# Layer 3's experts in slots of 256 rows for the first 24 row tiles, with a new order of steps

## The diff under test

The first window's slots hold 256 rows of one expert instead of 128, so it has 24 + 7 = 31 slots instead of 55 (62 blocks of 128 rows instead of 55); the last window keeps 23 slots of 128. A wide slot loads its weights once, its rows and results move as two 128-row blocks in one DMA, turning takes four transposes, up four matmuls of 256 columns, and down two pairs of 256 columns. Buffers for rows, turned rows, hidden values and results double in size; their numbers stay (6 for weights, 4 for rows, 3 for the others). They take part of a region that the attention held alone. The table of times is set anew. The diff, without the times of the attention steps:

```diff
-        self.xs_d = [... for i, n in enumerate((55, 23))]
+        self.xs_d = [... for i, n in enumerate((62, 23))]
...
 WINDOWS = ((0, 24), (24, 32))
-SLOTS = [2 * (hi - lo) + 7 for lo, hi in WINDOWS]
+WIDTH = (2, 1)
+SLOTS = [2 * (hi - lo) // n + 7 for (lo, hi), n in zip(WINDOWS, WIDTH)]
...
+def rows_of(table, w, j):
+    n = 128 * WIDTH[w]
+    return table[n * j:n * j + n, :].rearrange("(k p) c -> p k c", p=128)
...
-        self.WS, self.XS, self.XST = w.many(6, 1028), w.many(4, D), w.many(3, 2, 128)
-        self.HT, self.YS, self.Y2 = w.many(3, 2, 128), w.many(3, D), w.many(3, 2, D)
+        self.WS, self.XS, self.XST = w.many(6, 1028), w.many(4, 2, D), w.many(3, 2, 256)
+        self.HT, self.YS, self.Y2 = w.many(3, 2, 256), w.many(3, 2, D), w.many(3, 2, D)
...
-            sp.e.dma_start(self.XS[k % 4], c.xs_d[w][128 * j:128 * j + 128, :])...
+            sp.e.dma_start(self.XS[k % 4][:, 0:WIDTH[w], :], rows_of(c.xs_d[w], w, j))...
...
-            sp.e.dma_start(self.ys_d[w][128 * j:128 * j + 128, :], self.YS[k % 3])...
+            sp.e.dma_start(rows_of(self.ys_d[w], w, j), self.YS[k % 3][:, 0:WIDTH[w], :])...
...
+            nr = 128 * WIDTH[w]
             for cc in range(2):
-                i = tr(self.M2["ex", k][:, 128 * cc:128 * cc + 128], self.XS[k % 4][:, 128 * cc:128 * cc + 128], c.idf[:])
+                for n in range(WIDTH[w]):
+                    i = tr(self.M2["ex", k][:, nr * cc + 128 * n:nr * cc + 128 * n + 128],
+                           self.XS[k % 4][:, n, 128 * cc:128 * cc + 128], c.idf[:])
...
-                    i = mm(self.M2["eu", k][:, 128 * hc:128 * hc + 128], ws[:, lo:lo + 128], self.XST[k % 3][:, cc, :],
+                    i = mm(self.M2["eu", k][:, nr * hc:nr * hc + nr], ws[:, lo:lo + 128], self.XST[k % 3][:, cc, 0:nr],
...
-            for hc in range(2):
-                i = mm(self.M2["ey", k][:, 0:256], self.HT[k % 3][:, hc, :], ...)
+            for n in range(WIDTH[w]):
+                for hc in range(2):
+                    i = mm(self.M2["ey", k][:, 256 * n:256 * n + 256], self.HT[k % 3][:, hc, 128 * n:128 * n + 128], ...)
...
-PLAN, GATHER, START, PACE = (130.4, 172.4), (276.5, 492.2), (173.9, 270.1), (1.72, 3.37)
-SPREAD = (137.6, 193.3)
+PLAN, GATHER, START, PACE = (129.81, 254.15), (305.42, 488.24), (227.89, 291.78), (2.006, 3.801)
+SPREAD = (144.84, 213.68)
...
 pe
-           "m.pre": 29, "m.gate": 31.3, "m.weigh": 44.7, "m.up": 40.8, "m.down": 60.5,
-           "e.plan": 0.2, "e.turn": -2.3, "e.up": 2.8, "e.down": 5.6},
+           "m.pre": 30.41, "m.gate": 33.29, "m.weigh": 46.85, "m.up": 42.99, "m.down": 75.02,
+           "e.plan": -0.81, "e.turn": 0.28, "e.up": 5.99, "e.down": 8.81},
 dve
-           "e.plan": 1.7, "e.turn": -4.3, "e.down": 4.3, "e.add": 5.1},
+           "e.plan": 1.21, "e.turn": -5.37, "e.down": 2.69, "e.add": 0.33},
 pool
-             "e.dispatch": 3.3, "e.gather": 4.6},
+             "e.dispatch": -3.99, "e.gather": -14.06},
 sp
-           "e.weights": -4.8, "e.rows": -8.6, "e.store": 5.8, "e.add": 32.9},
+           "e.weights": -3.56, "e.rows": -8.22, "e.store": 13.83, "e.add": 53.65},
...
-        w = Carve(c.W, c.RA, c.RC)
+        w = Carve(c.W, c.RA, c.RC, c.RB[:, 2048:])
-        self.attn = Layer3Attention(c, w, Carve(c.RB))
+        self.attn = Layer3Attention(c, w, Carve(c.RB[:, 0:2048]))
```

More of the change, by code:

```diff
@@ L184, in __init__ @@
         self.cv = a["ctxT"].rearrange("(k p) n -> p k n", p=128)
-        self.xs_d = [nc.dram_tensor(f"expert_in{i}", (n * 128, D), F32).ap() for i, n in enumerate((55, 23))]
+        self.xs_d = [nc.dram_tensor(f"expert_in{i}", (n * 128, D), F32).ap() for i, n in enumerate((62, 23))]
         self.mask_d = nc.dram_tensor("mask_terms", (B, S), BF16).ap()
@@ L2361, in __init__ @@
         most, slots = max(tiles), max(SLOTS)
-        self.ys_d = [c.nc.dram_tensor(f"expert_out{i}", (n * 128, D), F32).ap() for i, n in enumerate(SLOTS)]
+        self.ys_d = [c.nc.dram_tensor(f"expert_out{i}", (n * 128 * k, D), F32).ap()
+                     for i, (n, k) in enumerate(zip(SLOTS, WIDTH))]
         self.TRI, self.ONE = w(128, dt=BF16), w(128, dt=BF16)
@@ L2407, in rows @@
             sp.wait_ge(sig("e_xTp"), k - 3)
-            sp.e.dma_start(self.XS[k % 4], c.xs_d[w][128 * j:128 * j + 128, :]).then_inc(sig(f"e_xs{k % 4}"), 16)
+            sp.e.dma_start(self.XS[k % 4][:, 0:WIDTH[w], :], rows_of(c.xs_d[w], w, j)).then_inc(sig(f"e_xs{k % 4}"), 16)
         def store(w, j):
@@ L2412, in store @@
             sp.wait_ge(sig("e_y"), k + 1)
-            sp.e.dma_start(self.ys_d[w][128 * j:128 * j + 128, :], self.YS[k % 3]).then_inc(sig(f"e_st{k % 3}"), 16)
+            sp.e.dma_start(rows_of(self.ys_d[w], w, j), self.YS[k % 3][:, 0:WIDTH[w], :]).then_inc(sig(f"e_st{k % 3}"), 16)
         def add(n):
@@ L2485, in plan @@
             done(v.e.tensor_reduce(n, TT, AX.X, ALU.add))
-            done(ts(u, n, 1.0 / 128, 127.0 / 256, ALU.mult, ALU.add))
+            rows = 128 * WIDTH[w]
+            done(ts(u, n, 1.0 / rows, (rows - 1) / (2.0 * rows), ALU.mult, ALU.add))
             done(ts(u, u, MAGIC, None, ALU.add))
@@ L2490, in plan @@
             done(tt(off, E, u, ALU.subtract))
-            done(ts(off, off, 128.0, 1.0, ALU.mult, ALU.add))
+            done(ts(off, off, float(rows), 1.0, ALU.mult, ALU.add))
             done(tt(off, off, S[:, :, nt - 1], ALU.subtract))
@@ L2520, in turn @@
             v.wait_ge(sig("e_xTp"), k + 1)
-            v.e.tensor_copy(self.XST[k % 3].rearrange("p c n -> p (c n)"), self.M2["ex", k][:, 0:256]).then_inc(sig("e_xT"), 1)
+            nr = 128 * WIDTH[w]
+            v.e.tensor_copy(self.XST[k % 3][:, :, 0:nr], self.M2["ex", k][:, 0:2 * nr].rearrange("p (c n) -> p c n", c=2)
+                            ).then_inc(sig("e_xT"), 1)
         def down(w, j):
@@ L2527, in down @@
             v.wait_ge(sig("e_dp"), k + 1)
-            v.e.tensor_copy(self.YS[k % 3], self.M2["ey", k][:, 0:256]).then_inc(sig("e_y"), 1)
+            v.e.tensor_copy(self.YS[k % 3].rearrange("p k n -> p (k n)")[:, 0:256 * WIDTH[w]],
+                            self.M2["ey", k][:, 0:256 * WIDTH[w]]).then_inc(sig("e_y"), 1)
         def add(k):
@@ L2549, in up @@
             for hc in range(2):
-                s.e.activation(self.HT[k % 3][:, hc, :], self.M2["eu", k][:, 128 * hc:128 * hc + 128], ACT.Silu,
+                s.e.activation(self.HT[k % 3][:, hc, 0:nr], self.M2["eu", k][:, nr * hc:nr * hc + nr], ACT.Silu,
                                bias=self.WS[k % 6][:, 1024 + hc:1025 + hc]).then_inc(sig("e_h"), 1)
@@ L2579, in up @@
             k = BEFORE[w] + j
-            ws = self.WS[k % 6]
+            ws, nr = self.WS[k % 6], 128 * WIDTH[w]
             for freed in self.M2.before(("eu", k)):
@@ L2596, in down @@
             p.wait_ge(sig("e_h"), 2 * k + 2)
-            for hc in range(2):
-                i = mm(self.M2["ey", k][:, 0:256], self.HT[k % 3][:, hc, :],
-                       self.WS[k % 6][:, 512 + 256 * hc:768 + 256 * hc], start=(hc == 0), stop=(hc == 1))
+            for n in range(WIDTH[w]):
+                for hc in range(2):
+                    i = mm(self.M2["ey", k][:, 256 * n:256 * n + 256], self.HT[k % 3][:, hc, 128 * n:128 * n + 128],
+                           self.WS[k % 6][:, 512 + 256 * hc:768 + 256 * hc], start=(hc == 0), stop=(hc == 1))
@@ L2600, in down @@
             i.then_inc(sig("e_dp"), 1)
         return {"e.plan": plan, "e.turn": turn, "e.up": up, "e.down": down}
-PLAN, GATHER, START, PACE = (130.4, 172.4), (276.5, 492.2), (173.9, 270.1), (1.72, 3.37)
-SPREAD = (137.6, 193.3)
+PLAN, GATHER, START, PACE = (129.81, 254.15), (305.42, 488.24), (227.89, 291.78), (2.006, 3.801)
+SPREAD = (144.84, 213.68)
 TIMES3 = {
-    "pe": {"late": 0, "g.fold": -82.7, "g.x": -6, "g.project": -0.4, "g.scores": 2.9, "g.turn": 6.4, "g.pv": 8.4,
-           "m.pre": 29, "m.gate": 31.3, "m.weigh": 44.7, "m.up": 40.8, "m.down": 60.5,
-           "e.plan": 0.2, "e.turn": -2.3, "e.up": 2.8, "e.down": 5.6},
[L2611 to L2615, removed]
-            "e.plan": 1.7, "e.turn": -4.3, "e.down": 4.3, "e.add": 5.1},
-    "pool": {"g.pv": 18.1,
-             "e.dispatch": 3.3, "e.gather": 4.6},
@@ new lines @@
+    "pe": {"late": 0, "g.fold": -21.65, "g.x": -13.85, "g.project": 0.79, "g.scores": 2.46, "g.turn": 6.29,
+           "g.pv": 7.51,
+           "m.pre": 30.41, "m.gate": 33.29, "m.weigh": 46.85, "m.up": 42.99, "m.down": 75.02,
+           "e.plan": -0.81, "e.turn": 0.28, "e.up": 5.99, "e.down": 8.81},
+    "act": {"late": 0, "g.fold": -60.01, "g.x": -15.3, "g.project": -1.5, "g.scores": 1.57, "g.turn": 3.61,
+            "m.pre": 28.7, "m.gate": 33.47, "m.weigh": 43.79, "m.up": 58.63,
+            "e.up": 40.54},
@@ L2619 @@
+    "dve": {"late": 0, "g.norm": -18.65, "g.project": 0.87, "g.scores": 4.35, "g.inverse": 6.21, "g.pv": 9.57,
+            "m.norm": 30.75, "m.gate": 34.72, "m.choose": 36.26, "m.weigh": 37.76, "m.down": 78.32,
```

(7 more changed lines are left out.)

## What the kernel has to compute

```python
def _L3_ffn_ref(x, gate_w, up_w, up_b, down_w, down_b, sh_up_w, sh_up_b, sh_down_w, sh_down_b):
    D_MODEL, HIDDEN, NUM_EXPERTS, TOP_K = 256, 256, 8, 2
    b, s, d = x.shape
    xf = x.reshape(-1, d)
    shared = silu(x @ sh_up_w + sh_up_b) @ sh_down_w + sh_down_b
    scores = softmax(xf @ gate_w.T, axis=-1)
    topk_w, topk_i = top_k(scores, TOP_K)
    topk_w = topk_w / (topk_w.sum(axis=-1, keepdims=True) + 1e-20)
    comb = (one_hot(topk_i, NUM_EXPERTS) * topk_w[..., None]).sum(axis=1)
    h = silu(einsum('nd,edh->neh', xf, up_w) + up_b)
    ye = einsum('neh,ehd->ned', h, down_w) + down_b
    return einsum('ned,ne->nd', ye, comb).reshape(b, s, d) + shared

x = x + _L3_xattn_ref(_layernorm(x), ctx_1024, ctx_1024, ...)   # causal
x = x + _L3_ffn_ref(_layernorm(x), ...)
```

## The kernel as it stood

| | |
|---|---|
| median of 3 runs | 3428.29 us (3427.11 to 3438.89) |
| the profiled execution: time, span | 3430.02 us, 3427.9 us |
| TensorE busy | 3067.7 us (89%) |
| VectorE busy | 2673.9 us (78%) |
| ScalarE busy | 2378.7 us (69%) |
| GpSimd busy | 2027.2 us (59%) |
| weights of one slot | 514.0 KB per load, 78 loads |
| rows of one slot | 128.0 KB per load, 78 loads |
| result of one slot | 128.0 KB per store, 78 stores |

### One profiled run, no edit

How to read it: one execution, slowest core, us unless ns; L and a number is a source line. 1 busy time by engine, 2 the same in 40 slices (tenths; PEclk the granted TensorE clock), 3 DMA queues, 4 the chain that set the end, 5 groups by cost and what they waited for, 6 DMA issues and landing times.

```text
span 3427.9 us, 64611 instructions
## 1 busy us (share of the span) xinstructions
PE 3067.7 (89%) x19421; PEld 2143.8 (63%) x19421; DVE 2673.9 (78%) x9949; ACT 2378.7 (69%) x7314; POOL 2027.2 (59%) x4023
## 2 busy tenths in 40 slices
PE   8999946967789999999999999999999998798784
PEld 5666624535556666666676676676666665675673
DVE  5666655639999999999999999999999853455334
ACT  6777711108889999999999999999999865332221
POOL 5666602437767777777777777777777633105206
PEclk9999967988889999999999999999999999899898
DMA  3220042450000000000000000000000000101898
GB/s 122 88 75 20 7 164 64 115 158 25 7 7 4 4 7 4 4 7 5 4 7 4 4 8 4 4 8 4 7 5 1 5 4 1 44 19 65 294 325 285
DMA packets 117200, 170.92 MB, mean 50 GB/s; under 512 B 11347, under 2 KB 95468, under 8 KB 116716
## 3 DMA queue, kind: packets, MB, share of 16 engines
q1 hardware_dynamic: 104438, 141.62, 12.5%
q0 software_dynamic: 12288, 25.18, 2.7%
q10 hardware_dynamic: 128, 0.00, 0.0%
HBM read 119.44 MB, written 45.75 MB: 48 GB/s over the span
## 4 chain that ended last, share of the span: by engine, by line
DVE 46%; PE 22%; issue 5%; ACT 5%; DMA 4%; POOL 4%; SPq 1%; POOLq 0%; DVEq 0%; ACTq 0%
DVE s_W L1317 9%; DVE s_W L1321 7%; DVE s_W L1303 5%; DVE s_W L1299 4%; DVE s_W L1308 4%; DVE s_W L1334 3%; PE ps L1492 2%; DVE s_st L197 2%; PE ps L1513 2%; PE ps L1523 2%; PE ps L864 1%; PE ps L1470 1%; PE ps L1504 1%; DVE s_W L232 1%; PE ps L1472 1%
## 5 line engine op out<-in xcount | busy, mean ns | idle before, releaser
L1228 POOL TENSOR_SCALAR s_W<-s_W 128x256 f32<-128x256 f32 x512 | 595.4, 1163 | 61.0 <-ACT s_W L1396 13.2
L1317 DVE MATCH_REPLACE8 s_W<-s_W 128x256 f32<-128x256 f32 x1024 | 409.5, 406 | 0.0
L1321 DVE MAX8 s_W<-s_W 128x8 f32<-128x256 f32 x1024 | 379.1, 410 | 0.0
L1492 PE MATMUL ps<-s_W 64*128 64x256 f32 x2048 | 366.6, 435 | 12.0 <-DVE s_W L1609 5.8
L1232 POOL TENSOR_TENSOR s_W<-s_W 128x256 f32<-128x256 f32 x512 | 363.3, 730 | 20.5
L1504 PE MATMUL ps<-s_idf,s_W 128*128 128x128 f32 x2048 | 333.6, 286 | 31.6 <-ACT s_W L1413 30.8
L1504 PEld LDWEIGHTS ps<-s_idf,s_W 128*128 128x128 f32 x2048 | 228.7, 143 | 170.2 <-issue 132.5
L1513 PE MATMUL ps<-s_W 128*64 128x256 f32 x2048 | 286.9, 402 | 39.0 <-ACT s_W L1430 32.8
L1430 ACT ACTIVATE s_W<-ps 128x512 f32<-128x512 f32 x512 | 308.6, 603 | 10.6 <-PE ps L1504 5.4
L1422 ACT ACTIVATE s_W<-ps,s_W 128x256 f32<-128x256 f32 x512 | 237.5, 471 | 110.7 <-DVE s_W L1334 110.5
L1253 POOL TENSOR_SCALAR s_W<-s_W 128x256 f32<-128x256 f32 x512 | 248.8, 498 | 86.0 <-DVE s_W L1339 86.0
(11 more groups left out here) (392 smaller groups left out, 8066.0 us busy)
## 6 DMA issues: line engine op xcount, KB each, us to landing
s_RA<-in_L_expert SPq DMA_DIRECT2D x52, 514.0 KB, 5.0
s_W<-in_ctxT SPq DMA_DIRECT2D x64, 256.0 KB, 2.7
s_RC<-in_L_expert SPq DMA_DIRECT2D x26, 514.0 KB, 5.1
s_RC<-expert_in SPq DMA_DIRECT2D x78, 128.0 KB, 4.9
expert_out<-s_RC SPq DMA_DIRECT2D x78, 128.0 KB, 4.9
expert_in<-s_W SPq DMA_DIRECT2D x5, 1152.0 KB, 5.9
s_W<-in_ctx SPq DMA_DIRECT2D x16, 256.0 KB, 3.3
s_RB<-in_F1T SPq DMA_DIRECT2D x8, 512.0 KB, 3.7
```

Source lines behind the costliest of these rows:

```text
L1228: at.append(g.did(g.e.tensor_scalar(cm[:, h, :], sc[:, h, :], sm[:, 48 + 8 * h + 7:48 + 8 * h + 8], NEG, ALU.is_lt, ALU.mult)))
L1317: cut_at.append(v.did(v.e.match_replace(out=cut[:, h, :], in_to_replace=m8[rnd][h], in_values=cut[:, h, :], imm_value=-3e38)))
L1321: i = v.e.max(m8[rnd + 1][h], cut[:, h, :])
L1492: i = mm(out[:, h, 0:256], q[64 * h:64 * h + 64, :], k[64 * h:64 * h + 64, :], start=True, stop=not first)
```

## Measured

Run time stayed within half a per cent, down by 0.41%.

Measured side by side, 20 runs each, the median fell from 3434.26 us (3425.73 to 3442.89) to 3419.64 us (3416.56 to 3426.57). The ratio is 0.9959, 95% interval [0.9952, 0.9967]: faster by 0.41%. The profiled execution took 3419.01 us, its span is 3417.2 us, 10.7 less than the span before.

A forecast was written before the change was run, and what follows sets the result against it. The prediction took the first window to turn from DMA-bound to TensorE-bound. Gains of 16 us there, 3 before it and 4 in the second window sum to 23 us, so 3405 us, 8 times in 10 between 3393 and 3423.

The forecast's parts named there:

- 23 us: Whole kernel: the summed gain, 16 + 3 + 4 us, giving 3405 us.
- The DMA engines are the bound: First window before the change: DMA 98% busy at 328 GB/s, 2.58 us a slot, while TensorE would need 1.98.
- 43 us of saved traffic: First window: weights loaded 31 times instead of 55, traffic 32.6 MB or 99 us; about 20 of 43 us left.
- The window's size: First window: turns TensorE-bound at 3.96 us a slot, 62 blocks or 123 us; 16 us gained after bubbles.
- 4 us of bubbles: First window: some 4 us lost from the about 20 us left of the DMA saving, which makes 16.
- the mis-sized term: Before the first window: TensorE's plan ahead of one more shared down step, 2 to 3 us gained; GpSimd's dispatch may wait.
- The second window: Second window: buffers full at its start, perhaps 4 us of its 71 gained; DMA stays the limit at 97%.
- The strongest way to the other side: First window: three result buffers and late stores stretch a slot to 5 us; window 155 us, kernel 3441 us.

## Review

### Why the gain was real, but less than predicted and not for the predicted reason

**The main cause.** The first expert window ran at the pace of SyncE, which for each slot reads the expert's number into a register and issues three DMAs, one after another. From the sixteenth slot on, one followed another every 2.36 us in the mean; the slots just before still ran at TensorE's 1.98. Slots of 256 rows need 31 such rounds instead of 55 and put the window on TensorE, 3.90 us a wide slot: from first up to first gather 143.7 us became 128.5. Not all of these 15.2 us come from the wide slots. With the new order and narrow slots the same stretch took 139.8 us, with one shared step moved ahead of the window; the wide slots took the other 11.3. The way to the window became 8.0 us longer. The two profiled executions differ by 10.7 us in the end, the medians of 20 runs by 14.6 (ratio 0.9959). Forecast were 23 us, counted from 3428.29 us, the median of 3 runs; 20 runs of the same kernel gave 3434.26.

**"The DMA engines are the bound" failed.** The prediction took a DMA share of 98% at 328 GB/s for a limit, and counted 43 us of saved traffic as the gain that TensorE would cut down. The 43 us were wrong as a sum too. They set the 142 us that the window took against 99 us of new traffic at 328 GB/s; at that rate the old traffic, 55 times 770 KB, is 132 us, so the saving is 33. The 142 us also held a shared step of TensorE and the ends of the window, so that 2.58 us a slot was above the steady 2.36.

Two variants of the kernel before show that the DMA engines were not the bound. With half of the weights not loaded the traffic fell to 226 GB/s and the stretch from last scatter to first gather stayed (155.2 us for 152.2). With the experts fixed in the program, so that the register read fell away and all traffic stayed, the same transfers ran at 379 GB/s and the stretch fell to 135.3 us; halving the weights as well brought only 134.0. The trace of the kernel before had it. SyncE's instructions follow each other, with only the register read and the small steps for the address between a rows' load (L2408) and the weights' load (L2402), and a store (L2413) comes 2.41 us after the last (start, us):

```profile
3232.89 0.43 SPq L2413 DMA_DIRECT2D expert_out<-s_RC  x1
3233.36 0.43 SPq L2408 DMA_DIRECT2D s_RC<-expert_in  x1
3234.91 0.34 SPq L2402 DMA_DIRECT2D s_RA<-in_L_expert  x1
3235.30 0.43 SPq L2413 DMA_DIRECT2D expert_out<-s_RC  x1
```

Between 3210 and 3300 us, 90 us, SyncE waited for others only this long (line and what it waited for: us in total, times, longest):

```profile
SPq L2413 <- DVE s_RC L2528: 9.5, 10, 5.0
SPq L2408 <- PE ps L2575: 2.1, 7, 0.5
```

In the changed kernel it waited 43.2 us of the same 90, nearly all for TensorE, so there it is not the bound (L2417 loads rows, L2411 weights, L2422 stores):

```profile
SPq L2417 <- PE ps L2591: 25.5, 19, 5.3
SPq L2411 <- PE ps L2616: 17.4, 21, 2.3
SPq L2422 <- DVE s_RC L2540: 0.3, 1, 0.3
```

What misled was that TensorE's own waits named the DMA: of 11.6 us between 3189 and 3326 us, 9.0 stood against the weights' loads. Such a load was issued late and landed some 5 us later, which looks like a slow transfer. The Trainium skill's page "Perfetto Trace Analysis", section "What 'DMA-bound' means", names apart a kernel that is bound on the sequencer that issues its DMAs, and knows it by a track that is solid DMA slices. The trace agrees on the bound but less on the sign: in a round of 2.36 us from one store to the next (narrow slots, half of the weights not loaded) three DMA issues are 1.20 us and the register read is 0.73. The Trainium skill's page "DMA: Bandwidth & Descriptors", section "Latency and other measured facts", puts the floor of a register load at about 600 ns. Here the longer part of the read took 0.56 us in the median of the kernel before and 0.27 in the changed one (between 3210 and 3300 us), which is below that floor, and the measurement decides.

**The window's size came out near, in part by luck.** Predicted were 3.96 us a wide slot, bound by TensorE, some 4 us of bubbles, and 16 us less. Measured were 3.90 us, 4.8 us of bubble in one place (two slots in 12.6 us instead of 7.8), and 15.2 us less from the first up, but 11.6 less from the last scatter, because the first up came later. That TensorE binds the wide window was right: with half of the down product left out it shrank from 128.5 to 110.4 us, and with half of the weights not loaded only to 124.2. That 16 came near 15.2 was luck: it was what a DMA bound that was not there left over, no row stood behind the 4 us of bubbles, and 3.9 of the 15.2 came with the new order alone, by which a shared step had left the window. The bubble is the second window's plan, 6.7 us of VectorE between two slots, behind a wait of 2.69 us for a store to land. With the plan moved ahead the stretch from last scatter to first gather fell by 3.4 us; with the plan in place but half of the weights not loaded the two slots took 8.4 us instead of 12.6.

**The way to the window was the mis-sized term.** The prediction gave the new order 2 to 3 us of gain there, because one shared step had moved behind the first plan. Measured were 8.0 us of loss. The first scatter came 4.4 us later, counted from the end of the block before. The traces of ten kernels, one each, sort themselves by that time: 203.0 to 208.8 us in five kernels with the new order, 198.9 to 199.2 in four with narrow slots and the old one, 201.6 in one with wide slots and the old one. That last kernel lost 3.1 us on the way to its first up, so the new order stands for some 5 of the 8.0, read from single traces that differ by up to 5.8 us for one order. With the new order and narrow slots the whole kernel was slower, ratio 1.0013 [1.0002, 1.0024]. Another 3.6 us went between last scatter and first up. In the old order TensorE waited there for the rows, 13.4 us in one piece, and did a shared step later, inside the window, where two ups stand 8.6 us apart instead of 2.0 for it; in the new one it had to finish all shared steps first, a stretch of them at a granted clock of 0.55, for the most part the lower of its levels, 1.2 GHz. The first row gives, after the stretch and its length, the busy time of TensorE, its weight loads, VectorE, ScalarE and GpSimd, the granted clock, the DMA share and GB/s; the two after it are pieces of the chain of waits (start, us), shared down matmuls both:

```profile
3159.50:3178.00 18.50, 18.50 (x37) 9.20 (x37) 4.69 (x29) 2.78 (x4) 14.23 (x15) 0.55 0.30 107
```

```profile
3159.53 1.91 PE ps L2352 x4
...
3189.80 1.06 PE ps L2352 x4
```

Four matmuls of one form took 1.91 us near the start of that stretch and 1.06 after it, at a granted clock of 1.00. Shortly ahead of it TensorE had stood still for 4.8 us, waiting for VectorE's normalised rows. Which single step of the new order delays the first scatter stays open; that was not tried.

**The second window** was to gain 4 us from full buffers and gained 1.8 with the tail; it stays near its DMA share of 96 to 97%. After the runs above that share does not show which engine sets its pace, and this was not tried either.

**The strongest way to the other side**, a loop of three result buffers and late stores stretching a slot to 5 us, did not set the pace: stores did take 5.2 to 5.3 us to land, but the slots kept 3.90 us. The loop was not idle, though. Between 3203 and 3318 us VectorE waited 53.0 us, 20 times, for a store to free a result buffer, and one such wait, ahead of the plan, belongs to the bubble.

### What to carry to other kernels

A DMA share near 100% and a chain full of DMA pieces do not show that bandwidth is the bound. Look at how long the issuing queue waits for anyone, and at the pace of its own instructions. Where the queue hardly waits, fewer and larger rounds, or one register read less per round, are worth more than fewer bytes; here taking the read out of the narrow kernel brought 16.9 us from last scatter to first gather, more than the 11.6 of the change, though with experts that were fixed instead of read. Wide slots cost 7 blocks more for unfilled ends, about 14 us of TensorE at 1.98 us each. When the bound moves to TensorE, every step that used to hide in its slack, such as a leftover shared step or a plan on VectorE, has to be placed anew.

### What the runs showed of the hardware

- The "busy share" of the DMA engines did not grow in step with what they moved: 98% at 328 GB/s, 102% at 379 GB/s and 76% at 226 GB/s. In one and the same stretch of the narrow kernel (3196 to 3300 us) it was 99% at 334 GB/s, and without the register read the engines moved 13% more.
- Reading one number into a register of SyncE took two steps, 0.56 us in the median (0.27 to 0.73 between 3210 and 3300 us of the kernel before) and 0.15 us, more than the issue of a 514 KB load (0.34 us). In the changed kernel, whose SyncE often waits, the first step took 0.27 us in the median.
- With less traffic, a store landed sooner: the median for 128 KB stores was 4.9 us at 328 GB/s and 3.0 us with half of the weights not loaded, at 226 GB/s.
